# Turning queries and keys with transposing DMAs in the projection stage of a fused language-model tower

## The chip, the cores and the metric

The kernel runs on one core of one Trainium2 chip. The metric is the device time of one execution in microseconds (us). A core has TensorE (PE in the profile, its weight loads PEld), VectorE (DVE), ScalarE (ACT), GpSimd (POOL) and SyncE (SP), which here only issues transfers, and 16 DMA engines that all queues share. Matmul results land in PSUM (eight banks); a DMA reads and writes SBUF and HBM, not PSUM.

## What is computed

The reference embeds 2048 tokens (width 256) from two tables, applies a layer norm, runs a causal 16-head attention (head width 64) with root-mean-square norms of queries and keys and a learned distance bias, and then a feed-forward part of three cycles. Cut to what the change touches:

```python
q = (x @ Wq).reshape(B, T, H, D)
k = (x @ Wk).reshape(B, T, H, D)
v = (x @ Wv).reshape(B, T, H, D)
q = _rmsnorm(q, q_rms_w)     # x * rsqrt(mean(x*x) + eps) * w, per head
k = _rmsnorm(k, k_rms_w)
gate_logits = einsum('bthd,hd->bht', k, u_n) / sqrt(D)
scores = einsum('bihd,bjhd->bhij', q, k) * scale + bias
y = softmax(scores) @ v
```

## The kernel before

The program has three stages: the projection of 16 tiles of 128 tokens (to about 213 us of the trace), attention over eight head pairs (to about 860 us) and the feed-forward part. The change lies in the first stage and in the short stretch behind it, called the lead here, in which TensorE computes the first score maxima and VectorE reads them.

Order is written out by hand: every engine has its own list of instructions, and semaphores tie the lists together. In the first stage each engine runs a function step(t, r, n) for t = 0 to 15, with r = t % 2 naming the half of a double buffer.

One tile goes this way. **TensorE** projects the queries into QB (two PSUM banks), the keys into KB, the gate logits, transposes the layer-normed X of the next tile, and projects the values into VB; each projection is 12 matmuls (project, L1195). **ScalarE** squares QB and KB into SQ (L944, L947). **VectorE** sums the squares by head into ms (L1606, L1608). ScalarE takes the root of all 32 sums at once (sr, L957), VectorE the reciprocals (rr, L1618), and scales QB into QN and KB into KN (L1630). **GpSimd** multiplies KN by the norm weights into KW (L770). Each of QN and KW is then split into two f16 halves that stand side by side, 64 + 64 columns a head: ScalarE rounds the high half (QT L964, KT L934), and VectorE (QT, L1635) or GpSimd (KT, L775) subtracts for the low half.

QT and KT hold tokens on partitions; attention needs them with the 128 rows of a head on partitions. Before the change TensorE turns them: 16 transposes of 128x128 f16 for the queries and 16 for the keys of each tile (L1208), a step late, into PSUM banks TA and TB. ScalarE copies the queries out into STQ (evac_q, L929) and VectorE the keys into STK (evac_k, L1599). TA also holds the gate logits and the transposed X, so these take turns. After each second tile SyncE stores STQ and STK to qT_d and kT_d in HBM (L517, L521), 1 MB each in runs of 512 bytes, and after each tile VS to v_d (L511, 512 KB).

GpSimd also issues the gathers of the token rows (L660, L661, L667), writes constant rows at t = 1, 3, 5, 7 (L702), splits the output weight at t = 8, 9 (L780), and works on the decay rows at t = 11, 12, 13 (L725 to L762).

Behind the tiles SyncE loads what the lead needs: the keys of the first 12 tiles (L527), queries (L537), the decay rows by way of c_d (L567, L530), then the tiles of the first head pair (L537 to L545), and it stores the last pair of tiles in between (L517, L521).

## Time and profile before

| | us |
|---|---|
| median of 3 runs | 1011.28 |
| lowest, highest | 1010.04, 1012.39 |
| the profiled execution | 1010.7 |
| its span in the trace | 1009.0 |
| TensorE busy | 952.7 (94%) |
| VectorE busy | 856.8 (85%) |
| ScalarE busy | 709.9 (70%) |
| GpSimd busy | 693.3 (69%) |

The profiled execution lies within 0.1% of the median; 1.7 us of it lie outside the span. Matmuls are pipelined, so a matmul of 390 ns in a row may start 230 ns behind the one before it: in this stage starts, not durations, tell what one costs.

### The profile page before, as it was taken

What the parts mean: (1) busy time and instruction counts of PE and PEld (TensorE: products, weight loads), DVE (VectorE), ACT (ScalarE), POOL (GpSimd) and SP (SyncE); (2) the same over time, 40 slices, a digit from 0 to 9 for tenths busy, and PEclk for the clock granted to TensorE, in tenths of its full rate; (3) what the DMA queues carried; (4) which work ended last, traced back from release to release, by engine and by line L of the source; (5) the groups of instructions that cost most, each with busy time, mean ns of one, the idle gap of its engine ahead of it and who ended that gap; (6) DMA issues with size and microseconds to landing.
All of it is one profiled execution on the core that took longest, in us unless ns stands there. A gap on an engine that the chain in (4) does not pass through costs nothing.

```text
span 1009.0 us, 21306 instructions
## 1 busy us (share of the span) xinstructions
PE 952.7 (94%) x7730; PEld 608.3 (60%) x7730; DVE 856.8 (85%) x1693; ACT 709.9 (70%) x1192; POOL 693.3 (69%) x598
## 2 busy tenths in 40 slices
PE   4899999968999999999999999999999999999996
PEld 2778777744565565555555555555456554797664
DVE  6788888888899799799799799899889978784776
ACT  4577777754677676776776776767677777687894
POOL 5888897653975975975876877786687598422343
PEclk8999999998999999999999999999999999999998
DMA  5244445495014113202402401402401200100002
GB/s 170 79 157 136 136 139 159 155 259 147 17 43 122 29 44 94 56 22 72 99 22 64 107 23 43 113 17 64 112 18 44 79 1 2 25 1 1 1 1 84
DMA packets 89872, 74.63 MB, mean 74 GB/s; under 512 B 7320, under 2 KB 85128, under 8 KB 89768
## 3 DMA queue, kind: packets, MB, share of 16 engines
q1 hardware_dynamic: 87655, 69.07, 24.2%
q0 software_dynamic: 1536, 2.11, 0.8%
q10 hardware_dynamic: 576, 2.10, 0.6%
q8 instruction: 62, 1.02, 0.4%
q14 instruction: 43, 0.34, 0.1%
HBM read 46.64 MB, written 27.61 MB: 74 GB/s over the span
## 4 chain that ended last, share of the span: by engine, by line
PE 61%; POOL 14%; issue 13%; DVE 7%; ACT 2%; DMA 2%; SPq 1%; POOLq 0%; DVEq 0%; ACTq 0%
PE PS L1308 18%; PE PS L1289 10%; PE PS L1344 9%; PE PS L1349 9%; PE PS L1435 4%; PE PS L1410 3%; POOL accl L820 2%; POOL KT L775 2%; DVE mxp L1653 2%; POOL acc L481 2%; PE PS L1321 2%; PE PS L1421 2%; POOL E L667 1%; POOL E L661 1%; PE PS L1347 1%
## 5 line engine op out<-in xcount | busy, mean ns | idle before, releaser
L1047 ACT ACTIVATE PB<-PS,bts 128x512 f32<-128x512 f32 (+3 forms) x640 | 381.7, 621 | 145.7 <-PE PS L1349 134.3
L481 POOL TENSOR_TENSOR acc<-acc,PB 128x512 f32<-128x512 f32 (+3 forms) x304 | 357.6, 1188 | 78.7 <-ACT PB L1047 64.6
L1653 DVE TENSOR_REDUCE mxp<-PS 128x1 f32<-128x512 f32 x384 | 255.8, 683 | 58.6 <-PE PS L1289 58.4
L1308 PE MATMUL PS<-PB,V 128*64 128x512 f32 (+3 forms) x1280 | 293.9, 529 | 0.0
L1289 PE MATMUL PS<-A,BM 128*64 128x512 f16 (+3 forms) x1280 | 236.8, 355 | 8.4 <-DMA A<-c_d 3.5
L1344 PE MATMUL PS<-B,A 128*64 128x512 f16 (+3 forms) x1280 | 239.1, 348 | 1.5 <-DVE mxp L1653 1.2
L1349 PE MATMUL PS<-B,A 128*64 128x512 f16 (+3 forms) x1280 | 238.9, 348 | 0.0
L481 DVE TENSOR_TENSOR acc<-acc,PB 128x512 f32<-128x512 f32 (+1 forms) x208 | 181.4, 872 | 3.9 <-ACT PB L1047 3.2
L1344 PEld LDWEIGHTS PS<-B,A 128*64 128x64 f16 x1280 | 87.8, 110 | 79.9 <-issue 49.3
L1650 DVE CUSTOM_DVE_ANT_0 PS<-PS,mask_m 128x128 f32<-128x128 f32 (+3 forms) x256 | 124.1, 494 | 6.1 <-PE PS L1289 5.7
L1349 PEld LDWEIGHTS PS<-B,A 128*64 128x64 f16 x1280 | 87.1, 110 | 58.6 <-issue 33.4
L1289 PEld LDWEIGHTS PS<-A,BM 128*64 128x64 f16 x1280 | 82.6, 110 | 66.0 <-DVE mxp L1653 27.1
L1308 PEld LDWEIGHTS PS<-PB,V 128*64 128x64 f32 x1280 | 94.7, 137 | 27.2 <-DVE OT L1682 1.7
L1195 PE MATMUL PS<-wh,XH 128*128 128x512 f32 x192 | 79.8, 416 | 2.7 <-ACT XH L918 1.0
L478 POOL TENSOR_TENSOR acc<-PB 128x512 f32<-128x512 f32 (+1 forms) x40 | 48.5, 1220 | 45.7 <-ACT PB L1047 45.7
L1195 PE MATMUL PS<-wh,XL 128*128 128x512 f32 x192 | 76.1, 396 | 0.0
L1195 PE MATMUL PS<-wl,XH 128*128 128x512 f32 x192 | 75.8, 395 | 0.0
L820 POOL TENSOR_TENSOR accl<-acc,acch 128x1024 f16<-128x1024 f32 x32 | 74.1, 2315 | 1.2 <-ACT acch L1030 1.2
L1347 PE MATMUL PS<-mask_s,identb 128*64 128x128 bf16 x512 | 60.5, 220 | 0.0
L770 POOL TENSOR_TENSOR KW<-KN,wqk 128x1024 f32<-128x1024 f32 x16 | 38.6, 2413 | 27.6 <-DVE KN L1630 23.2
L1347 PEld LDWEIGHTS PS<-mask_s,identb 128*64 128x64 bf16 x512 | 32.7, 110 | 36.3 <-issue 26.0
L837 POOL TENSOR_TENSOR TL<-TT,TH 128x512 fp32r<-128x512 f32 x13 | 17.4, 1335 | 39.7 <-ACT TH L1072 39.6
(229 smaller groups left out, 1462.8 us busy)
## 6 DMA issues: line engine op xcount, KB each, us to landing
v_d<-VS SPq DMA_DIRECT2D x16, 512.0 KB, 3.2
qT_d<-STQ SPq DMA_DIRECT2D x8, 1024.0 KB, 5.7
kT_d<-STK SPq DMA_DIRECT2D x8, 1024.0 KB
B<-qT_d SPq DMA_DIRECT2D x32, 256.0 KB, 4.0
A<-kT_d SPq DMA_DIRECT2D x32, 256.0 KB, 2.8
V<-v_d SPq DMA_DIRECT2D x32, 256.0 KB, 3.4
BM<-qT_d SPq DMA_DIRECT2D x32, 128.0 KB, 4.8
B<-qT_d SPq DMA_DIRECT2D x32, 128.0 KB, 3.7
```

The lines of the kernel that those rows point to most:

```text
L478: eng.tensor_tensor(dst, first[:, c0:], src, ALU.add).then_inc(s, 1)
L481: eng.tensor_tensor(dst, dst, src, ALU.add).then_inc(added(iv, k, hd)[0], 1)
L820: g.tensor_tensor(accl[:, :, :], acc[:, b % 2, :, :], acch[:, :, :], ALU.subtract).then_inc(acc_low, 1)
L1047: a.activation(PB[:, unit % P_RING, c0:], s_bank(unit)[:, c0:], ACT.Exp, bias=bts[:, par, hd, s_:s_ + 1], scale=0.125).then_inc(exp_done, 1)
L1195: last = pe.matmul(dst[:, ck, :], xs[:, r, half, :], ws[:, half, m, 512 * ck:512 * (ck + 1)], start=k == 0, stop=k == 5)
L1289: last = pe.matmul(dst[lo:lo + D, :], BM[:, hd, q0 + lo:q0 + lo + D], A1[:, r, hd, BLK * c:BLK * c + n], start=True, stop=True)
L1308: last = pe.matmul(o_bank(b)[rows, c0:], V[:, j, rows], PB[:, (2 * k + hd) % P_RING, c0:], start=j == 0, stop=j == block_tiles(b) - 1)
L1344: pe.matmul(dst[lo:lo + D, :], A1[:, par, hd, P * j + lo:P * j + lo + D], B1[:, hd, queries], start=True, stop=False)
L1347: pe.matmul(dst[lo:lo + D, 0:P], identb[:, lo:lo + D], mask_s[:, :], start=False, stop=False)
L1349: last = pe.matmul(dst[lo:lo + D, :], A2[:, hd, P * j + lo:P * j + lo + D], B2[:, hd, queries], start=False, stop=True)
L1650: v.tensor_tensor_reduce(out=src, in0=src, in1=mask_m[:, BLK - n:], scale=1.0, scalar=3 * NEG, op0=ALU.add, op1=ALU.max, accum_out=to).the ...
L1653: v.tensor_reduce(to, src, AX.X, ALU.max).then_inc(mx_read, 1)
```

## The change

The 32 transposes of a tile, the copies evac_q and evac_k and their waits are gone from TensorE, ScalarE and VectorE. SyncE instead issues, for each tile, one transposing DMA from QT[:, r] to its half of STQ (turn_q) and one from KT[:, r] to its half of STK (turn_k). Each reads 128 partitions of 4 KB and writes 128 partitions in runs of 256 bytes. The halves have semaphores of their own. ScalarE waits for the DMA of two tiles back before it writes a half of QT or KT again; SyncE waits for the store of STQ or STK before it fills the first half again.

Beside this the order within a step is new. Queries are squared first, ahead of the keys' high half of the tile before; they have a root, a reciprocal and a scaling of their own, ahead of the keys' sum. The values' copy VS goes ahead of the layer norm's root. TensorE projects the values in one piece.

The core of the diff:

```diff
+            def turn_q(t, r, n):
+                e.wait_ge(q_high, t + 1)
+                e.wait_ge(q_low, t + 1)
+                if r == 0:
+                    at_least(e, q_stored, n * 16)
+                e.dma_start_transpose(STQ[:, :, P * r:P * (r + 1)], QT[:, r, :, :].rearrange("p h d -> p (h d)")).then_inc(stq_filled[r], 16)
+            def turn_k(t, r, n):
+                e.wait_ge(k_high, t + 1)
+                e.wait_ge(k_low, t + 1)
+                if r == 0:
+                    at_least(e, k_stored, n * 16)
+                e.dma_start_transpose(STK[:, :, P * r:P * (r + 1)], KT[:, r, :, :].rearrange("p h d -> p (h d)")).then_inc(stk_filled[r], 16)
             for t in range(NT - 1):
-                store(t, t % 2, t // 2)
+                r, n = t % 2, t // 2
+                store(t, r)
+                turn_q(t, r, n)
+                turn_k(t, r, n)
+                if r == 1:
+                    stage_q(n)
+                    stage_k(n)
@@ loads of the first head pair, SyncE
             for c in range(NA // TPB):
+                if c == NA // TPB - 1:
+                    turn_q(NT - 1, 1, NT // 2 - 1)
+                    turn_k(NT - 1, 1, NT // 2 - 1)
                 load_b(0, c)
                 load_kv(0, c)
@@ step, ScalarE
+                if not first:
+                    keys_high(t - 1, 1 - r)
+                e.wait_ge(redq_done, t + 1)
+                a.activation(sr[:, 0:H], ms[:, 0:H], ACT.Sqrt, bias=eps_t[:, 0:1], scale=1.0 / D).then_inc(srq_ready, 1)
-                if not first:
-                    evac_q(t - 1, 1 - r, n_before, 0)
+                e.wait_ge(qn_ready, t + 1)
+                at_least(e, stq_filled[r], 16 * n)
+                a.activation(QT[:, r, :, D:P], QN[:, :, :], ACT.Copy).then_inc(q_high, 1)
                 e.wait_ge(redk_done, t + 1)
-                a.activation(sr[:, :], ms[:, :], ACT.Sqrt, bias=eps_t[:, 0:1], scale=1.0 / D).then_inc(sr_ready, 1)
+                a.activation(sr[:, H:], ms[:, H:], ACT.Sqrt, bias=eps_t[:, 0:1], scale=1.0 / D).then_inc(srk_ready, 1)
@@ step, TensorE
-                    first_queries(t - 1, 1 - r)
-                    at_least(e, v_copied, t)
-                    project(VB, 2, r, (0,))
-                    e.wait_ge(g_read, t + 1)
-                    if not last_t:
-                        e.wait_ge(xl_ready, t + 2)
-                    transposes(QT, 1 - r, 1, trq_done)
-                    project(VB, 2, r, (1,)).then_inc(v_done, 1)
-                    keys(t - 1, 1 - r)
+                    project(VB, 2, r, (0, 1)).then_inc(v_done, 1)
```

Three places show how the lists stand. First VectorE, one whole step in the middle of the projection, before (STQ, STK, QT, KT, QN, KN as above; ms the sums, sr the roots, rr their reciprocals):

```order
L1606 TENSOR_REDUCE ms<-SQ 128x16
L1608 TENSOR_REDUCE ms<-SQ 128x16
L1556 TENSOR_TENSOR XL<-PS,XH 128x256
L1618 RECIPROCAL rr<-sr 128x32
L1541 BN_AGGR mv<-bn 128x2
L1623 TENSOR_TENSOR GP<-graw,rr 128x32
L1630 TENSOR_TENSOR QN<-PS,rr 128x1024
L1546 RECIPROCAL lr<-ls 128x1
L1548 TENSOR_SCALAR nb<-lr,mv 128x1
L1630 TENSOR_TENSOR KN<-PS,rr 128x1024
L1599 COPY STK<-PS 128x8x128 x2
L1635 TENSOR_TENSOR QT<-QN,QT 128x16x64
```

The same engine and place, of the kernel after:

```order
L1581 TENSOR_REDUCE ms<-SQ 128x16
L1583 RECIPROCAL rr<-sr 128x16
L1574 TENSOR_TENSOR QN<-PS,rr 128x1024
L1587 TENSOR_REDUCE ms<-SQ 128x16
L1534 TENSOR_TENSOR XL<-PS,XH 128x256
L1519 BN_AGGR mv<-bn 128x2
L1599 RECIPROCAL rr<-sr 128x16
L1574 TENSOR_TENSOR KN<-PS,rr 128x1024
L1604 TENSOR_TENSOR GP<-graw,rr 128x32
L1524 RECIPROCAL lr<-ls 128x1
L1526 TENSOR_SCALAR nb<-lr,mv 128x1
L1609 TENSOR_TENSOR QT<-QN,QT 128x16x64
```

The two copies into STK are gone, there are two short reciprocals in place of one, and the scaling of the queries stands between the two sums.

Second ScalarE, one step in the same place, before:

```order
L934 ACTIVATE KT<-KW 128x16x64
L944 ACTIVATE SQ<-PS 128x1024
L947 ACTIVATE SQ<-PS 128x1024
L953 ACTIVATE XH<-PS 128x256
L929 ACTIVATE STQ<-PS 128x8x128
L957 ACTIVATE sr<-ms,eps_t 128x32
L960 ACTIVATE ls<-mv,eps_t 128x1
L929 ACTIVATE STQ<-PS 128x8x128
L964 ACTIVATE QT<-QN 128x16x64
L900 ACTIVATE XN<-E,nb,lr 128x256
L972 ACTIVATE VS<-PS 128x1024
```

And after:

```order
L955 ACTIVATE SQ<-PS 128x1024
L948 ACTIVATE KT<-KW 128x16x64
L959 ACTIVATE sr<-ms,eps_t 128x16
L962 ACTIVATE SQ<-PS 128x1024
L968 ACTIVATE XH<-PS 128x256
L971 ACTIVATE QT<-QN 128x16x64
L973 ACTIVATE sr<-ms,eps_t 128x16
L979 ACTIVATE VS<-PS 128x1024
L982 ACTIVATE ls<-mv,eps_t 128x1
L921 ACTIVATE XN<-E,nb,lr 128x256
```

The squaring of the queries went ahead of KT, the wait for GpSimd's KW now stands behind it, and both copies into STQ are gone.

Third SyncE, two tiles in the middle of the projection, before:

```order
L511 DMA v_d<-VS 128x1024
L517 DMA qT_d<-STQ 128x16x256
L511 DMA v_d<-VS 128x1024
L521 DMA kT_d<-STK 128x16x256
L511 DMA v_d<-VS 128x1024
```

And after, with what each waits for:

```order
L508 DMA v_d<-VS 128x1024 [waits v_copied]
L516 DMA_TRANSPOSE STQ<-QT 128x16x128 [waits q_stored,q_low,q_high]
L523 DMA_TRANSPOSE STK<-KT 128x16x128 [waits k_stored,k_low,k_high]
L508 DMA v_d<-VS 128x1024 [waits v_copied]
L516 DMA_TRANSPOSE STQ<-QT 128x16x128 [waits q_low,q_high]
L523 DMA_TRANSPOSE STK<-KT 128x16x128 [waits k_low,k_high]
L528 DMA qT_d<-STQ 128x16x256 [waits stq_filled1,stq_filled0]
L533 DMA kT_d<-STK 128x16x256 [waits stk_filled1,stk_filled0]
```

Four transposing DMAs for each two tiles now stand in the one queue that also holds the stores, each with waits of its own.

## Rows read from the trace of the kernel before

**Rows 1.** The page: span, and busy time of each engine.

```profile
span 1009.0 us, 21306 instructions
PE 952.7 (94%) x7730; PEld 608.3 (60%) x7730; DVE 856.8 (85%) x1693; ACT 709.9 (70%) x1192; POOL 693.3 (69%) x598
```

**Rows 2.** Busy time by stretch: stretch, length, busy (x instructions), granted clock, DMA share, GB/s.

```profile
76.80:122.10 45.30, 44.21 (x297) 35.95 (x297) 39.60 (x60) 32.70 (x44) 37.13 (x22) 1.00 0.49 152
...
213.60:235.10 21.50, 15.91 (x123) 7.30 (x123) 21.13 (x68) 4.86 (x8) 8.74 (x20) 0.84 0.89 247
```

**Rows 3.** GpSimd's line L770 over all 16 tiles: duration in ns, first and last start.

```profile
L770 POOL TENSOR_TENSOR KW<-KN,wqk x16: 2342/2402/2598, 38.6 to 210.1; 128x1024 f32<-128x1024 f32 x16
```

**Rows 4.** Groups by line, 76.8 to 122.1 us (four tiles): busy, mean ns | idle before.

```profile
L1635 DVE TENSOR_TENSOR QT<-QN,QT 128x1024 f16<-128x1024 f32 x4 | 9.8, 2455 | 0.0
...
L1599 DVE COPY STK<-PS 128x1024 f16<-128x1024 f16 x8 | 5.1, 679 | 0.0
...
L1608 DVE TENSOR_REDUCE ms<-SQ 128x16 f32<-128x1024 f32 x4 | 4.9, 1220 | 1.4 <-ACT SQ L947 1.4
L1606 DVE TENSOR_REDUCE ms<-SQ 128x16 f32<-128x1024 f32 x4 | 4.9, 1220 | 3.8 <-ACT SQ L944 3.8
...
L934 ACT ACTIVATE KT<-KW 128x1024 f16<-128x1024 f32 x4 | 4.2, 1058 | 5.9 <-POOL KW L770 5.9
...
L1618 DVE RECIPROCAL rr<-sr 128x32 f32<-128x32 f32 x4 | 1.4, 353 | 0.1
L957 ACT ACTIVATE sr<-ms,eps_t 128x32 f32<-128x32 f32 x4 | 1.3, 322 | 0.4
```

**Rows 5.** TensorE in order of time, the key transposes of one tile: start, us, what.

```profile
104.65 1.07 PE L1208 MATMUL PS<-ident,KT 128*128 128x128 f16 x16
105.52 0.48 PE L1195 MATMUL PS<-wh,XH 128*128 128x512 f32 x1
```

**Rows 6.** GpSimd's line L702, two of its four instructions: duration, first and last start.

```profile
L702 POOL IOTA BM<- x2: 1831/1832/1832, 101.7 to 124.4; 3x2048 f16 x2
```

**Rows 7.** GpSimd in order of time, tiles 8, 9 and 14 (columns as in Rows 5, [idle before]).

```profile
140.67 2.41 POOL L770 TENSOR_TENSOR KW<-KN,wqk 128x1024 f32<-128x1024 f32 x1 [0.29 <-DVE KN L1630]
...
147.20 2.37 POOL L780 TENSOR_TENSOR wpl<-wst,wph 128x1024 fp32r<-128x1024 f32 x1
...
152.30 2.40 POOL L770 TENSOR_TENSOR KW<-KN,wqk 128x1024 f32<-128x1024 f32 x1 [0.29 <-DVE KN L1630]
...
201.59 2.14 POOL L775 TENSOR_TENSOR KT<-KW,KT 128x1024 f16<-128x1024 f32 x1 [1.17 <-ACT KT L934]
```

**Rows 8.** Two stretches (columns of Rows 2): stores of STQ and STK; store of VS.

```profile
106.70:107.70 1.00, 1.00 (x6) 0.79 (x6) 1.00 (x3) 0.63 (x1) 1.00 (x1) 1.00 1.00 293
...
119.70:120.70 1.00, 1.00 (x6) 0.83 (x5) 1.00 (x1) 0.56 (x1) 0.85 (x2) 1.00 0.99 406
```

**Rows 9.** The page's DMA issues: count, KB each, median us from issue to landing.

```profile
qT_d<-STQ SPq DMA_DIRECT2D x8, 1024.0 KB, 5.7
```

**Rows 10.** SyncE's queue in order of time: one store in the projection.

```profile
118.70 0.32 SPq L511 DMA_DIRECT2D v_d<-VS  x1
```

**Rows 11.** SyncE's queue in order of time, behind the tiles.

```profile
200.45 3.75 SPq L527 DMA_DIRECT2D A<-kT_d  x1
204.24 2.34 SPq L537 DMA_DIRECT2D BM<-qT_d  x3
206.62 0.59 SPq L567 DMA_DIRECT2D c_d<-CT  x1
...
232.10 0.65 SPq L527 DMA_DIRECT2D A<-kT_d  x1
```

**Rows 12.** TensorE, the first matmuls of the lead.

```profile
213.59 0.85 PE L1289 MATMUL PS<-A,BM 128*64 128x128 f16 x12 [3.53 <-DMA A<-c_d]
```

**Rows 13.** ScalarE, the start of attention.

```profile
231.60 0.27 ACT L1040 ACTIVATE bts<-BT 128x80 f32<-128x80 f32 x1 [3.18 <-DMA kT_d<-STK]
235.10 0.69 ACT L1047 ACTIVATE PB<-PS,bts 128x512 f32<-128x512 f32 x1 [3.23 <-PE PS L1349]
```

More of the change, by code:

```diff
@@ L922, in _ @@
                     normed(1, 1)
-            def evac_q(t, r, n, k):
-                e.wait_ge(trq_done, t * 2 + k + 1)
-                if k == 0 and r == 0:
-                    at_least(e, q_stored, n * 16)
-                a.activation(STQ[:, 8 * k:8 * k + 8, P * r:P * (r + 1)],
-                             bank((TB, TA)[k]).bitcast(F16).rearrange("p (h n) -> p h n", n=P), ACT.Copy).then_inc(stq_filled, 1)
             def keys_high(t, r):
                 e.wait_ge(kw_ready, t + 1)
+                at_least(e, stk_filled[r], 16 * (t // 2))
                 a.activation(KT[:, r, :, 0:D], KW[:, :, :], ACT.Copy).then_inc(k_high, 1)
@@ L1203, in keep_busy @@
                     pe.matmul(dst, w[:, 0:P], w, start=True, stop=True)
-            def transposes(src, r, k, done):
-                for h in range(8):
-                    last = pe.transpose(bank((TB, TA)[k]).bitcast(F16)[:, P * h:P * (h + 1)], src[:, r, 8 * k + h, :], ident16[:, :])
-                last.then_inc(done, 1)
-            def first_queries(t, r):
-                e.wait_ge(q_high, t + 1)
-                e.wait_ge(q_low, t + 1)
-                transposes(QT, r, 0, trq_done)
-            def keys(t, r):
-                e.wait_ge(k_high, t + 1)
-                e.wait_ge(k_low, t + 1)
-                for k in range(2):
-                    e.wait_ge(stq_filled, t * 2 + k + 1)
-                    transposes(KT, r, k, trk_done)
             def key_rows(ts, tb):
@@ L1377, in _ @@
             e.wait_ge(v_copied, NT)
-            lead(0, LEAD_RING)
-            e.wait_ge(stk_filled, 2 * NT - 2)
-            first_queries(NT - 1, 1)
-            transposes(QT, 1, 1, trq_done)
-            lead(LEAD_RING, 2 * LEAD_RING)
-            keys(NT - 1, 1)
-            lead(2 * LEAD_RING, MAX_END[1] + 2)
+            lead(0, MAX_END[1] + 2)
             e.wait_ge(cp_ready, 2)
-            e.wait_ge(stk_filled, 2 * NT)
+            e.wait_ge(g_read, NT)
             key_rows(range(NA, NT), TA)
             e.wait_ge(nm_ready, 1)
+            e.wait_ge(ct_copied, 2)
             transpose_rows().then_inc(misc_done, 2)
@@ L1592, in _, with scaled @@
             norm(1, 1)
-            def evac_k(t, r, n):
-                for k in range(2):
-                    e.wait_ge(trk_done, t * 2 + k + 1)
-                    if k == 0 and r == 0:
-                        at_least(e, k_stored, n * 16)
-                    v.tensor_copy(STK[:, 8 * k:8 * k + 8, P * r:P * (r + 1)],
-                                  bank((TB, TA)[k]).bitcast(F16).rearrange("p (h n) -> p h n", n=P)).then_inc(stk_filled, 1)
+            def scaled(dst, src, k, s):
+                v.tensor_tensor(dst[:, :, :], src.rearrange("p a (h d) -> p (a h) d", d=D),
+                                rr[:, H * k:H * (k + 1)].rearrange("p (h o) -> p h o", o=1).broadcast_to([P, H, D]), ALU.mult).then_inc(s, 1)
             def step(t, r, n):
-                first, last = t == 0, t == NT - 1
+                last = t == NT - 1
                 near_end = t >= NT - 2
@@ L1606, in step @@
                 v.tensor_reduce(ms[:, 0:H], SQ[:, 0:H, :], AX.X, ALU.add).then_inc(redq_done, 1)
+                e.wait_ge(srq_ready, t + 1)
+                ch.inc(v.reciprocal(rr[:, 0:H], sr[:, 0:H]))
+                ch.wait(e)
+                scaled(QN, QB, 0, qn_ready)
                 e.wait_ge(sqk_ready, t + 1)
```

70 lines of the change are left out of this document (25 added, 45 removed).

## The prediction

> **What bounds the kernel now.** I read the page first [rows 1]: TensorE is busy 94% of the span, but the change lies in the projection, so only that stage counts. Its pace is the distance of the starts of GpSimd's KW over the 16 tiles [rows 3]: 210.1 - 38.6 = 171.5 us for 15 steps, 11.4 us a tile. The table by stretch [rows 2] gives four middle tiles in 45.3 us: TensorE busy 44.2, VectorE 39.6, GpSimd 37.1, ScalarE 32.7, that is 11.05, 9.9, 9.3 and 8.2 us a tile, at the full granted clock of 2.4 GHz. TensorE is the bound there. The groups by line [rows 4] show a second one just behind it: ScalarE waits 5.9 us in four tiles for GpSimd's KW before it rounds KT, and behind that, before the sum of the squared queries, VectorE waits 3.8 us (and 1.4 before the keys' sum).
>
> **TensorE.** The 32 transposes go. Sixteen of them take from 104.65 to the next projection at 105.52 [rows 5], 0.87 us, so 1.75 us a tile. What is left is 11.05 - 1.75 = 9.3 us a tile. Two smaller breaks between the halves of V go with them. TensorE then has 9.3 us and is no longer the first bound.
>
> **VectorE.** Two copies into STK go, 5.1/4 = 1.3 us a tile [rows 4]. One reciprocal of 0.35 us becomes two, each at most as long: +0.1 to +0.35, I take 0.2. The wait for KT ahead of the squares is gone, since the squares now stand first. A new wait comes in: between the queries' sum and their reciprocal stands ScalarE's root of 0.32 us [rows 4] and two handovers of about 0.05; I take 0.45. A reciprocal now stands directly ahead of each scaling, which waits for it: 0.15 twice. Sum: 9.9 - 1.3 + 0.2 + 0.45 + 0.3 = 9.55, with a rest of waits 9.65 us a tile. The root of the queries stands behind KT's high half on ScalarE. That half ends some 3.7 us after KN (KW 2.4, rounding 1.06, handovers) [rows 3, 4]; VectorE gets to the root 4.0 us after KN (gate product and norm 0.4, low half of QT 2.46, sum 1.2) [rows 4], so the half hides, with 0.3 us to spare. The root of the keys stands behind QT's high half, and is hidden by the keys' sum and the small work behind it.
>
> **ScalarE.** 8.2 us less 2.0 for the copies into STQ plus 0.3 for the second root is 6.5 us: no bound.
>
> **GpSimd.** Nothing is moved on it, but it is what comes next. It has 9.3 us of work in a mean tile with one or no block of constant rows. Tile 8 takes 152.30 - 140.67 = 11.63 us there, of which 2.4 are the split of the output weight [rows 7]; without it a tile takes 9.2 us. At t = 1, 3, 5, 7 the constant rows add 1.85 [rows 6]: 11.1 us. A pair of such tiles cannot run under 9.2 + 11.1 = 20.3 us, against 22.65 now: 2.3 us saved a pair, four pairs, 9.2 us. At t = 8 and 9 GpSimd holds the pace of 11.35 against 11.63: 0.5 in all. At t = 10, 11, 12 and 14 VectorE's 9.65 is free to show but for a table load at t = 12 (1 us): (11.4 - 9.65) x 4 - 1 = 6. At t = 13 the split of the decay rows fills GpSimd for 11.2 us: nothing. Sum of the stage: 15.7 us.
>
> **The DMA queue, the term on which it hangs.** No transposing DMA is in the trace. Each moves 512 KB, four of them for two tiles. The DMA engines are busy 0.49 of the time now [rows 2], 11.1 us of 22.65 for two tiles. With X for the time that one transposing DMA takes on the engines, two tiles need 11.1 + 4X. The nearest rows are the stretches of stores [rows 8]: runs of 4 KB go at 406 GB/s (524 KB in X = 1.3 us), runs of 512 bytes at 293 GB/s (1.8 us). Were the price that of a run whatever its length, 2048 runs of 256 bytes would cost what 1 MB costs in 2048 runs of 512 bytes, X = 3.6 us. Source rows are 4 KB long and only the written side is in short runs; the row nearest to it is the store of the same tile the other way, so I take 1.8, bounds 1.3 and 3.6. Two tiles then need 18.3 us, under the 20.3 of GpSimd: hidden. The cover ends at X = (20.3 - 11.1)/4 = 2.3; from X = (22.65 - 11.1)/4 = 2.9 on the change costs time.
>
> SyncE's list has a circle of its own: the store of STQ has to land (5.7 us) [rows 9] before the next queries are turned, then come four transposing issues and a store of VS (0.32) [rows 10], and the next store of STQ: 6.0 + 4Y, with Y the time from one such issue to the next. An ordinary issue takes 0.32, so Y is at least that and at most unbounded by any row; with Y = X = 1.8 the circle is 13.2 us, and it holds the pace only from Y = 3.6. ScalarE's new waits for the DMA of two tiles back have 20 us of distance and cost nothing so long.
>
> One page of the Trainium skill speaks for the fast end: "DMA: Bandwidth & Descriptors", Latency and other measured facts, gives a measured 261 GB/s for DMA transposes. By it X would be an estimated 2.0 us and the sum would stay. No row here shows it.
>
> **Behind the tiles.** The lead starts when the decay rows have come back from HBM (3.5 us of wait) [rows 12]. Ahead of them SyncE issues L527, L537, L567 at 200.45 to 207.2 [rows 11]; L527 takes 3.75 us there, since a 1 MB store is just ahead, but 0.65 at 232.1. That store now goes out a tile earlier, but SyncE instead waits for the keys' low half of tile 14, turns it, and only then goes on: c_d was issued at 206.6, 2.9 us after that low half ended (201.59 + 2.14 = 203.7) [rows 7], and would be issued now 1.8 + 0.65 + 2.3 = 4.8 us after it: +1.9. In the lead the DMA engines are busy 0.89 of the time and VectorE 21.1 of 21.5 us [rows 2]. Two more transfers of 1.8 there push back the landing of the last store of STK, for which ScalarE waits until 231.6; it then waits 3.2 more for TensorE [rows 13], which covers most: +1. VectorE has two copies less in the lead: -1.3. Sum +1.6, between 0 and +6.
>
> **Sum.** 1010.7 - 15.7 + 1.6 = 996.6 for an execution like the profiled one, 0.6 more for the median: 997.2. A sum by engine leaves handovers out; with 0.1 us in each of 15 steps (my choice, twice the 0.05 above) it is 1.5 more: **998.7**. With the bounds (9.3 to 10.0 for VectorE, 0 to 6 behind) the fast case reaches from 988 to 1008.
>
> **Rivals.**
>
> *The DMA engines become the bound.* Place: the 16 engines during the projection. Price 11.1 + 4X for two tiles, deciding from X = 2.9. For it: two more passes over Q and K, written in runs of 256 bytes, and a queue busy at 1.00 while it stores runs of 512 bytes [rows 8]. Against: reads are long runs. With X = 3.6: 25.5 us a pair, +2.85 x 7.5 = +21, and +5 behind: 1037. Chance 0.2, from 1008 to 1050.
>
> *A transposing DMA is worked off block by block.* Place: SyncE's queue. The DMA covers 16 blocks of 128x128. If each costs one ordinary issue of 0.32 [rows 10], Y = 5.1 us and the circle is 26.5 us, +3.9 x 7.5 = +29 and +8 behind: 1048. If each has the fixed part of a landing in series, 5.7 - 3.6 = 2.1 us [rows 8, 9], Y = 34 us, the circle 140 us, and the time about 1900. For it: no row shows the opposite. Against: an ordinary DMA of 128 rows has one fixed part. Chance 0.25, half of it above 1160. TensorE would idle then and its granted clock fall to a level that the lead shows (0.84) [rows 2], which is small beside this.
>
> The page "VectorE: DVE Perf Modes" of the Trainium skill, The three transpose paths, speaks for this rival: 1309 ns for one 128x128 block by DMA against 390 on TensorE. By it a DMA would take an estimated 21 us, two tiles 90, and the kernel about 1520. The two pages differ by ten times, and no row decides.
>
> *The pace stays.* The transposes leave, but KN, KW, KT's high half and the root of the queries form a chain: if that half comes later than the 0.3 us to spare (as at each tile after constant rows), VectorE waits for it. Each us of it costs one a tile; from 1.1 us a tile on nothing is gained: 1011. Chance 0.08.
>
> **How the numbers follow.** Fast case 0.47, DMA engines 0.2 (a twentieth of the whole still ends under 1009), block by block 0.25, same pace 0.08. A measurement of this kernel can tell 0.2% (2 us) from no change. Faster: 0.48; within 0.2%: 0.08; slower: 0.44. As cases of both signs hold most of the chance, the likeliest one's own range is 988 to 1008; the range for all reaches from 986 to 1160 and leaves out the upper half of the block by block rival and little else.
>
> **What would show it.** Right: a transposing issue of under 2 us in SyncE's queue with landings under 5 us; starts of KW 20 to 21 us apart for two tiles; VectorE's wait before the queries' reciprocal about 0.45 us; DMA share about 0.9 in the projection; the lead starting near 199 us. Wrong: KW's starts further apart than 22.7 us for two tiles, with ScalarE waiting for stq_filled or stk_filled ahead of QT or KT; a DMA share of 1.0; or a DMA_TRANSPOSE that holds SyncE for many us. If issue and landing are as I take them and the pace still is 11 us, the order of ScalarE's list is what I have wrong.

## The result, and the profile after

| | before | after |
|---|---|---|
| median, us | 1011.28 (7 runs) | 1015.16 (7 runs) |
| lowest, highest | 1009.49, 1012.39 | 1013.61, 1015.84 |
| span of the profiled execution | 1009.0 | 1013.5 |

The ratio is 1.0035, with an interval from 1.0025 to 1.0045: slower by 0.35%, where 998.7 was forecast. The changed kernel lost time although its tiles became faster. Three marks cut both traces into parts: the last start of KW, the first exponential of attention (ScalarE's first PB), and the end.

| us | before | after | difference |
|---|---|---|---|
| last KW starts | 210.1 | 199.8 | -10.3 |
| from it to the first exponential | 25.0 | 42.1 | +17.1 |
| from there to the end | 773.9 | 771.5 | -2.4 |

The page of the changed kernel (busy time by engine; queue: packets, MB, share of 16 engines):

```profile
span 1013.5 us, 20283 instructions
PE 927.8 (92%) x7218; PEld 585.2 (58%) x7218; DVE 836.9 (83%) x1677; ACT 683.1 (67%) x1176; POOL 694.7 (69%) x598
...
q1 hardware_dynamic: 154215, 85.85, 34.1%
```

The same queue, SyncE's, on the page of the kernel before:

```profile
q1 hardware_dynamic: 87655, 69.07, 24.2%
```

Here stands the price that no row of before could give. The queue kept 16 engines busy for 0.341 x 1013.5 = 345.6 us instead of 0.242 x 1009.0 = 244.2. The difference of 101.4 us, put down to 32 turning DMAs, is 3.17 us each. The third digit is not firm: the page gives the share to 0.1%, about 1 us, and e1 below, with the very packets of before, shows 241.5. The packets say the same of the shape: 66560 more, 2080 for each DMA, one for each run of 256 bytes and few beside them.

Busy time by stretch, after (columns of [rows 2]; the last two lines are the stretches shown there):

```profile
40.00:80.00 40.00, 36.71 (x169) 29.27 (x168) 33.30 (x56) 27.77 (x42) 35.91 (x23) 1.00 0.92 203
80.00:120.00 40.00, 36.38 (x167) 28.73 (x165) 32.21 (x52) 25.15 (x39) 35.64 (x22) 1.00 1.07 245
120.00:160.00 40.00, 33.07 (x153) 26.42 (x153) 33.08 (x50) 23.73 (x37) 34.64 (x21) 1.00 1.05 248
160.00:200.00 40.00, 30.61 (x136) 24.34 (x135) 30.02 (x45) 24.39 (x36) 24.31 (x24) 0.92 1.03 243
200.00:240.00 40.00, 15.30 (x92) 6.91 (x90) 21.65 (x70) 5.00 (x8) 11.91 (x21) 0.71 0.97 233
...
76.80:122.10 45.30, 41.05 (x186) 32.55 (x186) 37.40 (x65) 28.07 (x44) 39.63 (x26) 1.00 1.06 245
213.60:235.10 21.50, 13.49 (x85) 5.80 (x85) 19.55 (x63) 0.86 (x2) 0.87 (x2) 0.82 1.04 252
```

The DMA share is 0.92 at once and over 1.0 from 80 us on, where it was 0.49 [rows 2]. No compute engine is full there: TensorE has 41.05 of 45.3 us, GpSimd 39.63. From 200 to 240 us no compute engine is busy for more than 21.65 of the 40 us, and the DMA engines have 0.97.

Lines by tile (duration or time to issue in ns, least, median and most; first and last start):

```profile
L791 POOL TENSOR_TENSOR KW<-KN,wqk x16: 2375/2404/3379, 39.0 to 199.8; 128x1024 f32<-128x1024 f32 x16
...
L516 SPq DMA_TRANSPOSE STQ<-QT x16: 1972/4521/6076, 40.0 to 219.3; - x16
...
L523 SPq DMA_TRANSPOSE STK<-KT x16: 1443/2104/4464, 45.6 to 224.6; - x16
```

The first answers to [rows 3], 160.8 us for 15 steps instead of 171.5. The other two show that a turning DMA holds SyncE for 1.4 to 6 us, not 0.32 [rows 10].

The starts of KW, one by one: 39.0, 48.5, 59.6, 68.6, 79.7, 88.6, 99.7, 108.6, then 120.7, 133.0, 143.9, 153.9, 166.3, 177.9, 191.1, 199.8. The first seven steps take 9.95 us each. The next eight take 11.40. What happened between them stands in ScalarE's row at 117.78; the two behind it are the start of attention [rows 13]:

```profile
117.78 1.06 ACT L971 ACTIVATE QT<-QN 128x1024 f16<-128x1024 f32 x1 [3.00 <-DMA STQ<-QT]
...
239.20 0.27 ACT L1049 ACTIVATE bts<-BT 128x80 f32<-128x80 f32 x1 [10.72 <-DMA kT_d<-STK]
241.97 0.69 ACT L1056 ACTIVATE PB<-PS,bts 128x512 f32<-128x512 f32 x1 [2.50 <-PE PS L1332]
```

Two tiles ask the DMA engines for 11.1 + 4 x 3.17 = 23.8 us and take 20.0. So by the sum the work in the queue falls 3.8 us behind with each pair. The rows agree: tile 0's queries are ready at 39.91 us and go out at 39.98; tile 6's are ready at 100.03, go out at 110.09, 10 us late, and land by 117.78, which uses up nearly all of the 20 us that the double buffers give. Then ScalarE may not write QT for tile 8, because this DMA of two tiles back has not landed. It waits 9.4 us in three such places. From there on the pace is 11.4 us a tile, and the queue is still behind when the tiles end. (The share reads over 1.0 there, so two tiles get through in 22.8 us and not 23.8.)

SyncE's queue in order of time, two tiles in the middle and the place of [rows 11]:

```profile
95.56 3.45 SPq L516 DMA_TRANSPOSE STQ<-QT  x1
99.11 4.46 SPq L523 DMA_TRANSPOSE STK<-KT  x1
...
106.24 3.74 SPq L508 DMA_DIRECT2D v_d<-VS  x1
110.09 5.35 SPq L516 DMA_TRANSPOSE STQ<-QT  x1
...
198.31 5.19 SPq L516 DMA_TRANSPOSE STQ<-QT  x1
203.60 1.46 SPq L523 DMA_TRANSPOSE STK<-KT  x1
...
208.44 0.59 SPq L585 DMA_DIRECT2D c_d<-CT  x1
...
219.32 5.21 SPq L516 DMA_TRANSPOSE STQ<-QT  x1
224.62 2.04 SPq L523 DMA_TRANSPOSE STK<-KT  x1
...
229.93 3.56 SPq L533 DMA_DIRECT2D kT_d<-STK  x1
```

The store of VS takes 3.74 us to issue where it took 0.32 [rows 10]. That alone is no sign of full DMA engines: it stands right behind two stores of 1 MB now, and in that place it takes as long in a kernel whose DMA engines have a share of 0.54 from 80 to 120 us (e3, below). TensorE's rows of the same time, where [rows 12] had 3.53 us:

```profile
215.12 3.10 PE L1272 MATMUL PS<-A,BM 128*64 128x128 f16 x24 [13.31 <-DMA A<-c_d]
...
240.70 0.64 PE L1327 MATMUL PS<-B,A 128*64 128x512 f16 x2 [7.50 <-DMA B<-mrow]
```

### The profile page after: what moved, and what is told of

Same layout as the page of the kernel before. It is cut to its first block, busy times and chain, and to the rows that moved or that the text cites. A ratio compares the mean times of both kernels' runs of the same rounds, so it can differ in the third digit from the quotient of the medians.

```text
span 1013.5 us, 20283 instructions
## 1 busy us (share of the span) xinstructions
PE 927.8 (92%) x7218; PEld 585.2 (58%) x7218; DVE 836.9 (83%) x1677; ACT 683.1 (67%) x1176; POOL 694.7 (69%) x598
## 4 chain that ended last, share of the span: by engine, by line
PE 60%; POOL 13%; issue 10%; DVE 7%; DMA 4%; SPq 3%; ACT 3%; POOLq 0%; ACTq 0%
PE PS L1291 18%; PE PS L1272 10%; PE PS L1327 9%; PE PS L1332 9%; PE PS L1413 4%; PE PS L1388 3%; DMA STQ<-QT 2%; POOL accl L841 2%; POOL acc L481 2%; POOL KW L791 2%; PE PS L1304 2%; PE PS L1399 2%; POOL KT L796 1%; DMA E<-L_tok_special_table_dram,spec_ids 1%; PE PS L1330 1%
## 5 line engine op out<-in xcount | busy, mean ns | idle before, releaser
L1291 PEld LDWEIGHTS PS<-PB,V 128*64 128x64 f32 x1280 | 94.5, 137 | 27.5 <-DVE OT L1654 1.7
L1204 PEld LDWEIGHTS PS<-wh,XH 128*128 128x128 f32 x192 | 37.6, 196 | 39.0 <-issue 26.0
L1330 PEld LDWEIGHTS PS<-mask_s,identb 128*64 128x64 bf16 x512 | 33.0, 111 | 36.1 <-issue 26.0
L791 POOL TENSOR_TENSOR KW<-KN,wqk 128x1024 f32<-128x1024 f32 x16 | 40.8, 2547 | 15.1 <-DVE KN L1574 11.8
```

The source lines that it names most:

```text
L791: g.tensor_tensor(KW[:, :, :], KN[:, :, :], wqk[:, :].rearrange("p (o d) -> p o d", o=1).broadcast_to([P, H, D]), ALU.mult).then_inc(kw_re ...
L1204: last = pe.matmul(dst[:, ck, :], xs[:, r, half, :], ws[:, half, m, 512 * ck:512 * (ck + 1)], start=k == 0, stop=k == 5)
L1291: last = pe.matmul(o_bank(b)[rows, c0:], V[:, j, rows], PB[:, (2 * k + hd) % P_RING, c0:], start=j == 0, stop=j == block_tiles(b) - 1)
L1330: pe.matmul(dst[lo:lo + D, 0:P], identb[:, lo:lo + D], mask_s[:, :], start=False, stop=False)
```

## The experiments

The edits are shown cut, with "..." for what is left out. They stand against the changed kernel, but for e5 (against e2), e9 (against e5) and e12 (against e8).

All times are medians, ratios are against runs of the kernel before on the same chip, and each experiment has four or five runs. "Pace" is the mean distance of KW's starts over steps 1 to 7 and 8 to 15; "stretch" runs from the last KW to the first exponential. From there to the end every one of these kernels took 771 to 772.5 us, but e1 and the kernel before 774 to 775, so the marks carry the differences; where these 2 to 3 us of the later stages come from was not taken apart.

| kernel | us | ratio (interval) | pace, us | last KW | stretch |
|---|---|---|---|---|---|
| before | 1011.3 | | 11.3, 11.5 | 210.1 | 25.0 |
| after | 1015.2 | 1.0035 (1.0025 to 1.0045) | 9.95, 11.4 | 199.8 | 42.1 |
| e1 order alone | 1023.5 | 1.0119 (1.0105 to 1.0133) | 11.8, 12.5 | 221.9 | 26.4 |
| e2 keys by DMA | 1037.3 | 1.0260 (1.0242 to 1.0277) | 12.6, 13.0 | 230.9 | 32.7 |
| e3 no turns | 993.6 | 0.9823 (0.9808 to 0.9838) | 9.95, 10.5 | 192.3 | 27.9 |
| e4 plain, 256 bytes | 1004.5 | 0.9932 (0.9914 to 0.9951) | 9.95, 10.7 | 193.9 | 36.6 |
| e5 keys by DMA, 2 | 1001.2 | 0.9904 (0.9887 to 0.9920) | 10.0, 10.9 | 195.8 | 31.5 |
| e6 lead first | 1015.8 | 1.0042 (1.0026 to 1.0059) | 9.95, 11.4 | 200.3 | 42.8 |
| e7 half the turns | 998.4 | 0.9871 (0.9855 to 0.9888) | 9.95, 10.5 | 192.6 | 32.9 |
| e8 turns alone | 1027.4 | 1.0163 (1.0146 to 1.0180) | 11.9, 11.8 | 216.8 | 36.0 |
| e9 store keys first | 1003.9 | 0.9931 (0.9918 to 0.9945) | 10.0, 10.9 | 196.1 | 32.9 |
| e10 no late turns | 1000.3 | 0.9895 (0.9880 to 0.9910) | 9.95, 11.4 | 199.1 | 27.5 |
| e11 plain, 4 KB | 998.2 | 0.9869 (0.9854 to 0.9884) | 9.95, 10.7 | 193.6 | 31.7 |
| e12 turns alone, low half late | 1019.6 | 1.0080 (1.0064 to 1.0095) | 11.4, 11.4 | 210.8 | 36.1 |

The first theory (D) is that the time which the turning DMAs take of the 16 DMA engines is what costs. Its rivals are the new order, the place in SyncE's queue, the time that SyncE is held, and the count of DMAs.

**e1: the order of the changed kernel, but TensorE turns as before.**

```diff
@@ SyncE
-                turn_q(t, r, n)
-                turn_k(t, r, n)
@@ TensorE, ScalarE, VectorE
+                    first_queries(t - 1, 1 - r)
...
+                    keys(t - 1, 1 - r)
...
+                    evac_q(t - 1, 1 - r, n_before, 0)
...
+                    evac_k(t - 1, 1 - r, n - 1 if r == 0 else n)
```

> The changed order of a step (queries squared first, a root and a reciprocal of their own) with all 32 turns of a tile back on TensorE and the copies back on ScalarE and VectorE. Theory D (the 16 DMA engines became the bound, and TensorE was the bound before): TensorE still has about 11.05 us of work a tile, so KW's starts stay 11.1 to 11.4 us apart; time 1008 to 1012 us, DMA share of the projection about 0.49. Rival O (the new order, not the DMAs, made the first tiles of the changed kernel 1.4 us shorter): starts about 10.1 us apart, time near 1000 us.

Measured 1023.5, outside both forecasts (1008 to 1012, near 1000). The order by itself costs 12 us. TensorE shows the place, from 80 to 120 us:

```profile
L1209 PE MATMUL PS<-ident,QT 128*128 128x128 f16 x56 | 4.3, 220 | 2.6 <-DVE graw L1626 2.6
```

Its second half of transposes needs bank TA, and VectorE reads the gate logits out of TA (graw) only after it has scaled the queries: 0.86 us each time in a tile that TensorE already filled for 11.05. The sum, 11.9, is the pace of the first steps. So by the trace this order does not suit a kernel with all 32 transposes and their use of TA; no run moves the reading of graw to test it.

**e2: keys by DMA, queries by TensorE through one bank.**

```diff
@@ SyncE
+                if r == 0 and t > 0:
+                    stage_q(n - 1)
                 store(t, r)
-                turn_q(t, r, n)
                 turn_k(t, r, n)
                 if r == 1:
-                    stage_q(n)
                     stage_k(n)
@@ TensorE
+                    queries(t - 1, 1 - r, 0)
                     project(VB, 2, r, (0,))
+                    queries(t - 1, 1 - r, 1)
                     project(VB, 2, r, (1,)).then_inc(v_done, 1)
```

> Only the keys are turned by DMA; the queries are turned by TensorE and copied by ScalarE, in the changed order. Theory D: two tiles need 11.1 us of the DMA engines plus two turning DMAs of 3.2 us, 17.4 us, under the 20 us that the other engines need; KW's starts about 10.2 us apart over all plain tiles, DMA share about 0.85, the lead starting before 208 us and attention before 236 us; time 1002 to 1007 us. Rival S (one long issue in SyncE's queue is enough to hold it, whatever the engines have left): the lead still starts later than 213 us, time 1011 us or more.

Measured 1037.3, not the 1002 to 1007 of D; 1011 or more was rival S, one long issue in SyncE's queue. The DMA share is 0.68, so the DMA engines are not full here. A long wait that the trace shows is for STQ, which is filled, stored and filled again (over the whole kernel, line by line):

```profile
L941 ACT ACTIVATE STQ<-PS x32: 1013/1025/1035, 44.3 to 243.3; 128x1024 f16<-128x1024 f16 x32
...
its engine sat idle before it (us, times) until:
  DMA qT_d<-STQ: 19.0, 6
```

**e3: as the changed kernel, nothing turned from tile 2 on.**

```diff
-                e.dma_start_transpose(STQ[:, :, P * r:P * (r + 1)], ...)
+                if t < 2:
+                    e.dma_start_transpose(STQ[:, :, P * r:P * (r + 1)], ...)
```

The same stands for STK, and the waits for the DMAs that are gone are gone too; the kernel leaves out the turning of 14 tiles.

> The changed kernel without turning DMAs from tile 2 on: STQ and STK keep what tiles 0 and 1 left in them and are stored again and again, so the turning of 14 tiles is left out. It shows what the change could give at most. Theory D: DMA share back to about 0.5 to 0.55, KW's starts 10.1 us apart, the lead starting near 203 us, attention near 227 us, time about 1001 us (14 us under the changed kernel). Rival O2 (TensorE's, VectorE's or GpSimd's chain in the new order is what stops the gain from tile 8 on): starts stay above 11 us apart from tile 8 on, time above 1010 us.

Measured 993.6, 7 us under the 1001 that D gave: 21.6 us of the changed kernel's time are the 28 turning DMAs. This queue took 0.259 x 991.8 = 256.9 us, so the four that are left cost 12.7 us over before, 3.2 each, but 1 us of rounding in the share is a quarter of a us here. It is also the test of the sum for the three compute engines. And it answers the store of VS above, behind two stores of 1 MB at a DMA share of 0.54 from 80 to 120 us:

```profile
96.94 3.68 SPq L508 DMA_DIRECT2D v_d<-VS  x1
```

**e4: a plain DMA of the same bytes in the place of each turning one.**

```diff
+                    e.dma_start(STQ[:, :, P * r:P * (r + 1)], STQ[:, :, P * r:P * (r + 1)])
```

> As e3, but in the place of each turning DMA from tile 2 on stands an ordinary DMA of the same 512 KB in runs of 256 bytes (a half of STQ or STK onto itself), with the same waits; the turning of 14 tiles is left out. Theory D with the price in the short runs: an ordinary DMA takes the engines about as long as a turning one (3.2 us by the share of the changed kernel), time within 2 us of the changed kernel's 1015. Rival T (the turning itself costs; 256-byte runs alone go at the rate of other stores, 1.8 us): DMA share about 0.85, time 1002 to 1007 us.

```profile
q1 hardware_dynamic: 153767, 85.85, 31.9%
...
L519 SPq DMA_DIRECT2D STQ<-STQ x14: 599/685/1222, 64.3 to 207.7; - x14
...
L529 SPq DMA_DIRECT2D STK<-STK x14: 722/2302/5207, 66.5 to 208.4; - x14
```

Measured 1004.5, in the range of rival T (1002 to 1007), with a share of 0.98 where it had 0.85. The queue took 319.6 us, 62.7 over e3 for 28 DMAs: 2.24 us each. So of the 3.17 some 2.24 belong to 512 KB in runs of 256 bytes and 0.93 to the rest, the turning. (The plain DMA also reads in runs of 256 bytes, where the turning one reads 4 KB, so the split is rough.) The tiles run almost as in e3 (two ask for 20.1 us and take 20), but the stretch is 8.7 us longer: at a share of 0.98 the queue ends late. The two lines below the queue's show that SyncE is held for 0.7 us by the plain DMAs of STQ and for 2.3 us by those of STK.

**e11: the same in runs of 4 KB.**

```diff
-                    e.dma_start(STQ[:, :, P * r:P * (r + 1)], STQ[:, :, P * r:P * (r + 1)])
+                    e.dma_start(STQ[:, 8 * r:8 * r + 8, :].rearrange("p h t -> p (h t)"), STQ[:, 8 * r:8 * r + 8, :].rearrange("p h t -> p (h t)"))
```

> As e4 (from tile 2 on each turning DMA is replaced by a plain DMA of 512 KB from STQ or STK onto itself, so nothing is turned), but in runs of 4 KB instead of 256 bytes. It prices the runs. By [rows 8] one should take 1.3 us of the 16 engines (e4 2.24, turning 3.17). Theory D: two tiles then ask for 11.1 + 4 x 1.3 = 16.3 us, the pace is that of e3, DMA share 0.75 in 80 to 120 us, time 995 to 999 us. Rival (the count of DMAs in SyncE's queue costs, not their engine time): as e4, 1004 us.

```profile
q1 hardware_dynamic: 100007, 85.85, 29.6%
```

Measured 998.2, with (295.2 - 256.9) / 28 = 1.37 us each. The same number of DMAs of the same bytes at the same places gives 998.2, 1004.5 or 1015.2 us as each takes 1.37, 2.24 or 3.17 us of the engines, and 993.6 without them. The count of DMAs is not it. SyncE's time is not kept apart by this, since it goes the same way: a plain DMA of 4 KB runs holds SyncE for 0.47 us at the median. From 80 to 120 us the share was 0.81, not 0.75, and the stretch is 3.8 us longer than in e3.

**e7: half of the turning DMAs.**

```diff
-                e.dma_start_transpose(STK[:, :, P * r:P * (r + 1)], ...)
+                if t < 2:
+                    e.dma_start_transpose(STK[:, :, P * r:P * (r + 1)], ...)
```

> As the changed kernel, but the turning of the keys is left out from tile 2 on (STK keeps old data and is stored as before), so half of the turning DMAs are gone. Theory D: a threshold. Two tiles ask the DMA engines for 11.1 + 2 x 3.17 = 17.4 us, under 20.3, so the pace is that of e3 without any (10.3 us a tile), and the time is 994 to 998 us. Rival (every turning DMA costs its share of the 21.6 us between e3 and the changed kernel, by contention or by the time that SyncE is held): half of it, 1004 us.

Measured 998.4, a hair above the range of D (994 to 998) and far from 1004. The tiles show a clean threshold: the last KW starts at 192.6 against 192.3 with no turns and 199.8 with all. Only the stretch pays for half of them, 32.9 us between 27.9 and 42.1. SyncE is held in this kernel too (3.7 us for the median turning DMA), and the tiles do not mind.

**e6: the two turning DMAs of tile 14 behind the loads of the lead.**

```diff
-                turn_q(t, r, n)
-                turn_k(t, r, n)
+                if t < NT - 2:
+                    turn_q(t, r, n)
+                    turn_k(t, r, n)
+            turn_q(NT - 2, 0, NT // 2 - 1)
+            turn_k(NT - 2, 0, NT // 2 - 1)
```

> As the changed kernel, with the two turning DMAs of tile 14 moved behind the loads of the lead (keys of 12 tiles, queries, c_d) in SyncE's queue. Theory D (the DMA engines have a debt, and attention waits for every store of STK): the lead starts 5 to 9 us earlier than at 215.1, but the last store of STK does not land earlier, the first exponential stays at 238 to 244, the time within 3 us of 1015. Rival S (the order in SyncE's queue costs what was lost behind the tiles): lead and first exponential both start 6 to 9 us earlier, time 1006 to 1009.

```profile
209.69 10.17 PE L1275 MATMUL PS<-A,BM 128*64 128x128 f16 x52 [7.39 <-DMA A<-c_d]
...
240.49 0.27 ACT L1052 ACTIVATE bts<-BT 128x80 f32<-128x80 f32 x1 [17.37 <-DMA kT_d<-STK]
```

The lead starts 5.4 us earlier, ScalarE waits 6.6 us longer, and the time is 1015.8, as D said. ScalarE waits for the last store of STK, and TensorE behind it for B<-mrow (in the changed kernel until 239.20 and 240.70 us). Both stand last in a queue whose whole work has not changed.

**e10: tiles 12 to 15 not turned.**

```diff
-                e.dma_start_transpose(STQ[:, :, P * r:P * (r + 1)], ...)
+                if t < 12:
+                    e.dma_start_transpose(STQ[:, :, P * r:P * (r + 1)], ...)
...
-                e.dma_start_transpose(STK[:, :, P * r:P * (r + 1)], ...)
+                if t < 12:
+                    e.dma_start_transpose(STK[:, :, P * r:P * (r + 1)], ...)
```

> As the changed kernel, but queries and keys of tiles 12 to 15 are not turned (STQ and STK keep older data and are stored as before). Theory D (a debt of the DMA engines, worked off only where two tiles ask for less than they give): KW starts as in the changed kernel up to tile 12 (near 166), then 11.7, 11.7 and 8.8 us apart, the last at 198; from it to the first exponential 28 us as in e3 instead of 42, so exponential near 226, time 999 to 1001. Rival (the 17 us lost behind the tiles come from further back, or from TensorE's lower clock there): the stretch stays above 36 us, time 1008 or more.

```profile
160.00:200.00 40.00, 30.80 (x136) 24.51 (x135) 30.46 (x45) 24.37 (x35) 24.84 (x24) 0.90 0.83 217
...
224.30 0.27 ACT L1051 ACTIVATE bts<-BT 128x80 f32<-128x80 f32 x1 [5.38 <-DMA kT_d<-STK]
```

Measured 1000.3, expected 999 to 1001. The stretch falls from 42.1 to 27.5 us, as short as with no turn at all. So nearly all of the 17 us lost behind the tiles go away with the eight turning DMAs of the last four tiles, which stand in a queue that is already late. TensorE's granted clock is 0.90 here from 160 to 200 us, about that of the changed kernel, and does not decide.

**e8: turning by DMA, the order of before.**

```diff
                 e.wait_ge(redk_done, t + 1)
-                a.activation(sr[:, H:], ms[:, H:], ACT.Sqrt, ...).then_inc(srk_ready, 1)
+                a.activation(sr[:, :], ms[:, :], ACT.Sqrt, ...).then_inc(sr_ready, 1)
```

> Turning by DMA as in the changed kernel, but the order of squares, roots, reciprocals and scalings is that of the kernel before. It completes the square: neither 1011.3, order alone 1023.5, both 1015.2. Theory D (the DMA engines bound two tiles at 11.1 + 4 x 3.17 = 23.8 us from the middle of the stage on, whatever the order): 1013 to 1019 us, DMA share 1.0 or more in 80 to 200 us. Rival A (the order costs 12 us by itself in both settings, so the turns save 8): 1003 us. Rival C (the order is needed, since ScalarE waits for KW ahead of the squares): above 1019.

Measured 1027.4, above D (1013 to 1019). Only rival C, that the order is needed, had this sign, and ScalarE's wait for KW ahead of the squares is a part of it. The pace is 11.9 us from the first tile, with a DMA share under 1.0. GpSimd and VectorE at one tile:

```profile
98.06 3.32 POOL L791 TENSOR_TENSOR KW<-KN,wqk 128x1024 f32<-128x1024 f32 x1 [3.29 <-DVE KN L1599]
...
96.76 1.21 DVE L1599 TENSOR_TENSOR KN<-PS,rr 128x1024 f32<-128x1024 f32 x1
...
97.89 1.21 DVE L1602 TENSOR_TENSOR QT<-QN,QT 128x1024 f16<-128x1024 f32 x1
```

KW takes 3.32 us where it took 2.40 [rows 7]. It starts 0.17 us behind VectorE's subtraction for QT's low half, which ends at 99.10; 99.10 + 2.40 is 101.50, and KW ends at 101.38. In the kernel before the subtraction was the later of the two, because the copies into STK stood ahead of it, and it took 2.46 us [rows 4]. The one that starts second waits for the first. And KW lies in a circle: KW, KT's high half, both squares, the sums, the root, both scalings, KW.

**e12: e8 with 1.2 us of idle work on VectorE ahead of that subtraction.**

```diff
+                e.wait_ge(qn_ready, t + 1)
+                v.tensor_reduce(idle[:, :], QN[:, :, :], AX.X, ALU.add)
                 e.wait_ge(q_high, t + 1)
                 v.tensor_tensor(QT[:, r, :, 0:D], QN[:, :, :], QT[:, r, :, D:P], ALU.subtract).then_inc(q_low, 1)
```

> As e8, with one more VectorE instruction a tile: a sum over QN into a tile that nobody reads, 1.2 us, between the scaling of the keys and the low half of QT. In e8 GpSimd's KW takes 3.31 us where it takes 2.40 before, and it starts 0.2 us behind QT's low half on VectorE; before, the two copies into STK stood between. Theory P (GpSimd's KW is held while that subtraction of VectorE runs, and KW lies in the circle KW, KT, squares, sums, KN): KW takes 2.4 us again, a tile 0.9 us less than 11.9, time 1014 to 1020, although work is added. Rival (something else stretches the circle): KW stays at 3.3 us, or the time stays at 1027 or more.

```profile
96.18 2.38 POOL L792 TENSOR_TENSOR KW<-KN,wqk 128x1024 f32<-128x1024 f32 x1 [1.89 <-DVE KN L1600]
...
97.13 2.51 DVE L1605 TENSOR_TENSOR QT<-QN,QT 128x1024 f16<-128x1024 f32 x1
```

Measured 1019.6: work was added and the time fell by 7.8 us. KW takes 2.4 us again and the subtraction 2.5. So the square of order and turns (1011.3, 1023.5, 1027.4, 1015.2) does not add up, because each half alone runs into a wait of its own: the turns alone into KW's circle, which e12 tests, and the order alone into graw, which is only read from a trace. At 1019.6 this kernel is still 4.4 us above the changed one, with a pace of 11.4 from the first tile; why was not taken apart.

**e5: keys by DMA once more, with the store of STK behind that of STQ and the layer norm's root earlier.**

```diff
                 if r == 0 and t > 0:
                     stage_q(n - 1)
+                    stage_k(n - 1)
-                if r == 1:
-                    stage_k(n)
@@ ScalarE
+                    a.activation(ls[:, r, :], mv[:, r, 1:2], ACT.Sqrt, ...)
                 if not first:
                     evac_q(t - 1, 1 - r, n_before, 1)
```

> Keys turned by DMA, queries by TensorE, with the new order. Against e2 three things differ: SyncE stores STQ and STK behind the next even tile's queries instead of ahead of the values' store, and the layer norm's root goes ahead of the second copy into STQ. Theory D (engine time of a turning DMA, 3.17 us): two tiles ask the 16 DMA engines for 11.1 + 2 x 3.17 = 17.4 us, under the 20.3 of GpSimd, so they bind nothing; e2 was slow from its queue and from the one STQ that is filled, stored and filled again. Then the pace is 10.2 to 10.6 us a tile, the last KW starts at 194 to 199 us, the time is 998 to 1005 us. Rival (copies into STQ and TensorE's transposes in this order are what costs, as in e1, where all were on TensorE): pace 11.9 us or more, 1015 us or more.

```profile
80.00:120.00 40.00, 40.00 (x233) 32.79 (x232) 34.09 (x57) 32.49 (x48) 35.91 (x23) 1.00 0.85 223
...
224.62 0.27 ACT L1054 ACTIVATE bts<-BT 128x80 f32<-128x80 f32 x1 [7.55 <-DMA kT_d<-STK]
```

Measured 1001.2, ratio 0.9904: 10 us faster than the kernel before and 14 faster than the changed one. TensorE is busy all of the time, GpSimd 0.90, the DMA engines 0.85. No copy into STQ waits for its store any more. The edit has two changes against e2, where the text above counts three, and which of them gave 36 us was not taken apart. Such a turning DMA holds SyncE for 1.9 us at the median:

```profile
L516 SPq DMA_TRANSPOSE STK<-KT x16: 1783/1938/5800, 45.1 to 206.4; - x16
```

**e9: e5 with the last store of STK ahead of two thirds of the loads.**

```diff
             for c in range(NA // TPB):
-                if c == NA // TPB - 1:
-                    turn_k(NT - 1, 1, NT // 2 - 1)
                 load_b(0, c)
                 load_kv(0, c)
+                if c == 0:
+                    turn_k(NT - 1, 1, NT // 2 - 1)
+                    stage_k(NT // 2 - 1)
```

> As e5 (keys by DMA, queries by TensorE), with the turning and the store of the last tile's keys put ahead of the loads for the second and third block of queries in SyncE's queue. In e5 ScalarE waits 7.6 us for that store, until 224.6, and its turning DMA holds SyncE 5.8 us. With two thirds of those loads behind it the store should land at 219 to 222; the next wait is then the one for B<-mrow. Theory S (where the DMA engines are not full, share 0.86, the order in the queue counts): first exponential 2 to 4 us earlier than at 227.4, time 997 to 1000. Rival (the total of DMA work ahead of attention counts, as in e6): within 1.5 us of 1001.2.

```profile
203.80 4.76 SPq L516 DMA_TRANSPOSE STK<-KT  x1
212.10 0.38 SPq L525 DMA_DIRECT2D kT_d<-STK  x1
...
223.95 2.63 SPq L558 DMA_DIRECT2D B<-mrow  x4
...
217.88 0.27 ACT L1054 ACTIVATE bts<-BT 128x80 f32<-128x80 f32 x1 [0.83 <-DMA kT_d<-STK]
228.97 0.69 ACT L1061 ACTIVATE PB<-PS,bts 128x512 f32<-128x512 f32 x1 [10.82 <-PE PS L1354]
...
227.70 0.64 PE L1349 MATMUL PS<-B,A 128*64 128x512 f16 x2 [5.93 <-DMA B<-mrow]
```

Both theories missed. The wait for the store shrank from 7.6 to 0.8 us, as meant, and attention still began 1.6 us later: SyncE stood from 208.6 to 212.1 for the turning DMA to land, so every load behind it, B<-mrow last, came later, and TensorE needs that row. In e5 the same time was filled with loads.

## Why the prediction was wrong

The stage without the queue was sized rightly, somewhat low. I gave TensorE 9.3 us and a pair of tiles 20.3 us by GpSimd; e3 and the first seven steps of the changed kernel take 20.0 for a pair (9.95 a tile). e3's last KW starts 17.8 us earlier than before, where the sum gave 15.7, less 1.5 for handovers that turned out not to be needed. VectorE does not hold the later tiles at 9.65 us: e3 has steps of 8.7 and 10.0 us there. The wait ahead of the queries' reciprocal was 0.38 us in a quiet tile, for 0.45, but 17.2 us over the 16 tiles of the changed kernel, since ScalarE's root also stands behind its wait for KW: at 103.63 us VectorE has waited 1.68 us, of which ScalarE waited 1.65 for KW. GpSimd bounds these tiles, so it did not decide. The rival that the pace stays, by the order of ScalarE's list, did not come about.

**The step that failed is the term X.** I took 1.8 us for a turning DMA, because runs of 512 bytes had gone at 293 GB/s and the read side was in long runs; it is 3.17. I had written that the cover ends at 2.3 and that the change costs time from 2.9. The runs lie on either side of these: at 2.24 (e4) the tiles are still fast, and at 3.17 they are not and the kernel is slower; nothing between was run. The bound of 3.6 was near, and for a wrong reason in part: a run does not cost the same whatever its length (256 bytes: 2.24 us for 512 KB), but the turning adds some 0.93. The 261 GB/s of the Trainium skill ("DMA: Bandwidth & Descriptors", Latency and other measured facts) would have given an estimated 2.0 us. The runs do not agree: 524 KB took 3.17 us, which is 165 GB/s, and the measurement decides.

**The second failure is the sum behind the tiles**, +1.6 where +17.1 came. It was made of waits one by one (c_d 1.9 later, one landing 1 later), as if the queue were empty when the tiles end. With 23.8 us of work asked in 20, it is not. In numbers: c_d was issued at 208.44, 11.6 us after the end of tile 14's low half of the keys (196.8) and not 4.8. The lead started at 215.1 instead of 199. The last store of STK went out at 229.9, behind two turning DMAs that held SyncE for 7.3 us, and B<-mrow, for which TensorE waits after it, at 236.6. e6 shows that moving two turning DMAs within the queue gives nothing, e10 that leaving out the last eight gives 14.6 us of the stretch.

**The rival of the DMA engines** had the mechanism (share above 1.0, ScalarE waiting for stq_filled) and gave 1037 for X = 3.6. By its own formula with 3.17 the loss in the stage would be (23.8 - 22.65) x 7.5 = +8.6 and, with 5 behind, the time 1024. The stage in fact gained 10.3, since the first seven steps ran on the buffers' distance before the queue was felt: I had said of the 20 us of distance only that the new waits cost nothing, not that they can be spent. So the stage was overestimated as a loss and the stretch behind it underestimated, and the two errors cancel in part. Its chance of 0.2 was low for a kernel whose four new DMAs had no row; the chances for a slower kernel came to 0.44. The signs that I had named for being wrong all came: a DMA share of 1.0 and more, a DMA_TRANSPOSE of up to 6.1 us in SyncE's queue, ScalarE waiting for stq_filled, and pairs of KW 22.8 us apart.

The worse case of the block by block rival is out: 4.3 to 8.4 us to land, against 34. Its milder case was an issue of 5.1 us, and a turning DMA of queries did hold SyncE for 4.5 us at the median, one of keys for 2.1.

Not all is settled. Is the limit the DMA engines' time or the time for which SyncE is held? No run keeps the two apart. Between two stores of VS behind the stores of 1 MB (106.24 to 127.87 us in the changed kernel) SyncE's issues add up to 19.9 of 21.6 us. The same sum is 13.9 of 20.4 in e4, 14.6 of 20.1 in e7 and 9.2 of 20.0 in e11, and the DMA share falls with it: 1.07, 0.98, 0.85, 0.81. For the DMA engines speaks that a turning DMA holds SyncE for only 2.0 to 2.8 us in the first two tiles of the changed kernel and for 1.9 in e5, at shares of 0.92 and below. Against it stands e7, where at 0.85 the queries' DMA holds SyncE for 3.7 us at the median. Four of them at 2 us, with the 5.6 us that the other issues of two tiles take in e3, would be 13.6 us of 20 (an estimate). So what is above that looks like waiting for a queue that is full. That is argued and not shown.

## What to carry to other kernels

Work moved from engines to DMAs must be added up against the DMA engines' own time for a whole period of the loop, with a price measured for that very form of transfer; if the sum is above the period, buffers hide it for some periods and the debt comes due behind the loop, where something waits for the last store. Move half of the work then, if half fits under the bound: in e5 that took this kernel to 1001 us, though the same half in e2, with another order of stores and of ScalarE's list, took 1037. A change of two parts should be run as a square, since each part alone can run into a wait that the other removes.
